# A depthwise causal filter: one of its four pieces moved to TensorE as diagonal matmuls

### What does this kernel compute?

```python
def _causal_conv(x, dw, pw):            # x: X_high.real (29 per chunk) or X_high.imag
    xc = x.reshape(B * nc, L, D).transpose(0, 2, 1)
    xp = jnp.pad(xc, ((0, 0), (0, 0), (KS - 1, 0)))                 # KS = 7
    y = jax.lax.conv_general_dilated(xp, dw, window_strides=(1,), padding='VALID',
            dimension_numbers=('NCH', 'OIH', 'NCH'), feature_group_count=D)
    y = jax.nn.gelu(y, approximate=False)
    y = jnp.einsum('ncl,oc->nol', y, pw)
    ...
A_high = jax.lax.complex(H_r * g, H_i * g) + X_high                 # g: a gate per chunk, channel
```

### Which lines change?

The third piece (second half of the channels, real part, `N_PE = 2`) is taken from ScalarE's first tap and from VectorE's list. VectorE builds seven 128x128 diagonal matrices once, each with one tap's coefficients on the diagonal, and TensorE multiplies them with the shifted input, all seven adding up in one PSUM bank; two banks alternate. The matmuls for batch i+1 stand at the start of the round of batch i. The GELU of this piece reads PSUM.

```diff
+        conv_ps = [ctx.enter_context(nc.psum_tensor(f"h_conv_ps{n}", [P, 512], F32)) for n in range(2)]
+        diagonal = sb("diagonal", [P, TAPS, P])
...
-        NV = NP_ - 1
+        NV = NP_ - 2
+        N_PE, N_POOL = NP_ - 2, NP_ - 1
+        ON_ACT = [n for n in range(NP_) if n != N_PE]
+        NA = len(ON_ACT)
...
-                        for n in range(NP_):
+                        for n in ON_ACT:
                             need(act, act_done, (i - 1) * NP_ + n + 1)
                             first_tap(i + 1, 1 - par, n)
...
+                            elif n == N_PE:
+                                act.wait_ge(convolved, i + 1)
...
-                            act.activation(act_f[:, k, lo:hi], filt[:, par, k, lo:hi], ACT.Gelu).then_inc(act_done, 1)
+                            src = conv_ps[par][:, 0:hi - lo] if n == N_PE else filt[:, par, k, lo:hi]
+                            act.activation(act_f[:, k, lo:hi], src, ACT.Gelu).then_inc(act_done, 1)
...
+                k, r = PIECES[N_PE]
+                for t in range(TAPS):
+                    dve.tensor_scalar(diagonal[:, t, :], ident[:, :], taps[:, r, k, t:t + 1], None, ALU.mult
+                                      ).then_inc(diagonal_ready, 1)
...
+                def convolve(b, par):
+                    need(pe, act_done, b * NP_ + (N_PE + 1 - 2 * NP_))
+                    for t in range(TAPS):
+                        src, acc, tap = piece(b, par, N_PE, t)
+                        k, r = PIECES[N_PE]
+                        lo, hi = columns(r)
+                        ins = pe.matmul(conv_ps[par][:, 0:hi - lo], diagonal[:, t, :], src, start=(t == 0), stop=(t == TAPS - 1))
+                    ins.then_inc(convolved, 1)
+
+                pe.wait_ge(diagonal_ready, TAPS)
+                convolve(0, 0)
+
                 def slot(i, at, par):
+                    if at is None or at + 1 < B:
+                        convolve(i + 1, 1 - par)
```

More of the change, by code:

```diff
@@ L315, in mix_high @@
         inverted = sem("inverted")
+        diagonal_ready = sem("diagonal_ready")
+        convolved = sem("convolved")
         added = sem("added")
@@ L355, in slot @@
                     if exists(at, 0):
-                        pool.wait_ge(tap0_done, i * NP_ + NP_)
+                        pool.wait_ge(tap0_done, i * NA + NA)
                         for t in range(1, TAPS):
-                            src, acc, tap = piece(i, par, NV, t)
+                            src, acc, tap = piece(i, par, N_POOL, t)
                             pool.wait_ge(product_ready, i * (TAPS - 1) + t)
@@ L375, in products @@
                     for t in range(1, TAPS):
-                        src, acc, tap = piece(b, par, NV, t)
+                        src, acc, tap = piece(b, par, N_POOL, t)
                         need(act, pool_step, b * (TAPS - 1) + (t + 1 - TAPS))
@@ L418, in filter_batch @@
                             if t == 1:
-                                dve.wait_ge(tap0_done, b * NP_ + n + 1)
+                                dve.wait_ge(tap0_done, b * NA + n + 1)
                             else:
```

### Where does the old version spend its time?

How to read it: one execution, slowest core, us unless ns; L and a number is a source line. 1 busy time by engine, 2 the same in 40 slices (tenths; PEclk the granted TensorE clock), 3 DMA queues, 4 the chain that set the end, 5 groups by cost and what they waited for, 6 DMA issues and landing times. The chain is left out here.

```text
span 2477.7 us, 49238 instructions
## 1 busy us (share of the span) xinstructions
PE 2182.4 (88%) x15501; PEld 1041.0 (42%) x15501; DVE 1836.3 (74%) x5634; ACT 1254.5 (51%) x2587; POOL 675.0 (27%) x700
## 2 busy tenths in 40 slices
PE   4456699949999994899999999999999985999998
PEld 4445547735555551233333333333333322555554
DVE  7799825548888874777777778778777745887886
ACT  2254415513333331577777777777777761333332
POOL 5443202213343331111111111111111101333433
PEclk8778899979999996899999999999999996999999
DMA  6000000030000000111111111111111101000000
GB/s 211 0 1 0 0 0 1 1 133 1 0 0 0 0 1 23 45 45 45 44 42 43 40 43 41 45 42 44 45 45 45 41 6 35 26 17 25 17 25 26
DMA packets 87016, 77.22 MB, mean 31 GB/s; under 512 B 32447, under 2 KB 77215, under 8 KB 86191
## 3 DMA queue, kind: packets, MB, share of 16 engines
q1 hardware_dynamic: 86838, 75.00, 10.2%
HBM read 49.21 MB, written 25.73 MB: 30 GB/s over the span
## 5 line engine op out<-in xcount | busy, mean ns | idle before, releaser
L1293 DVE CUSTOM_DVE_ANT_0 b_biased<-b_s_ps,b_bias_tab 128x512 bf16<-128x512 f32 x1024 | 666.1, 688 | 213.2 <-PE b_s_ps L1425 191.1
L1197 ACT ACTIVATE b_probsT<-b_t_ps,b_s_unscale 128x512 f32<-128x512 f32 x1024 | 645.9, 683 | 245.4 <-PE b_t_ps L1445 239.2
L1711 ACT ACTIVATE part_f<-experts__f,gscaled_f 128x256 f32<-128x256 f32 x512 | 214.6, 470 | 445.7 <-PE experts__f L1939 445.7
L1939 PE MATMUL experts__f<-w_hi_f,xT_hi_f 128*128 128x512 f16 x1024 | 390.7, 382 | 0.0
L1939 PE MATMUL experts__f<-w_lo_f,xT_hi_f 128*128 128x512 f16 x1024 | 390.6, 381 | 0.0
L1939 PE MATMUL experts__f<-w_hi_f,xT_lo_f 128*128 128x512 f16 x1024 | 390.1, 381 | 0.0
L1666 POOL TENSOR_TENSOR pair_f<-part_f 128x512 f32<-128x512 f32 x128 | 167.8, 1311 | 452.9 <-ACT part_f L1711 452.9
L1136 POOL TENSOR_TENSOR b_parts<-b_xn,b_zero 128x512 f16<-128x512 f32 x64 | 67.5, 1054 | 819.1 <-ACT b_xn L1181 661.1
L1462 PE MATMUL b_o_ps<-b_probsT,b_v_sb 128*32 128x512 f32 x2048 | 272.7, 604 | 16.0 <-DVE b_o_tok L1324 14.8
L1818 DVE SCALAR_TENSOR_TENSOR acc_f<-experts__f,gscaled_f,acc_f 128x256 f32<-128x256 f32 x384 | 185.8, 484 | 102.9 <-PE experts__f L1939 91.3
L1425 PE MATMUL b_s_ps<-b_k_stacks,b_q_stacks 48*128 48x512 f16 x1024 | 203.0, 393 | 32.7 <-DMA b_k_stacks<-b_probsT 21.7
(11 more groups left out here) (201 smaller groups left out, 3400.8 us busy)
## 6 DMA issues: line engine op xcount, KB each, us to landing
b_q_stacks<-b_q_parts SPq DMA_DIRECT2D x384, 32.0 KB, 1.8
b_k_stacks<-b_k_parts SPq DMA_DIRECT2D x384, 32.0 KB, 1.8
xres<-in_x_dram SPq DMA_DIRECT2D x16, 512.0 KB, 4.3
b_q_parts<-b_parts SPq DMA_DIRECT2D x32, 256.0 KB, 2.0
b_k_parts<-b_parts SPq DMA_DIRECT2D x32, 256.0 KB, 2.0
out_dram<-xres SPq DMA_DIRECT2D x16, 512.0 KB, 2.9
b_bias_tab<-b_ext SPq DMA_DIRECT2D x1, 4352.0 KB, 14.1
w_f<-in_few_dram SPq DMA_DIRECT2D x2, 2048.0 KB
```

The costliest lines, as they stand in the source:

```text
L1197: act.activation(probsT[:, kt, 2 * hp + e, :], bank(t_ps, e, t)[:, :], ACT.Exp, scale=s_unscale[:, 0:1]).then_inc(exp_done, 1)
L1293: dve.tensor_tensor_reduce(out=biased[:, t % 2, e, :], in0=bank(s_ps, e, t)[:, :], in1=bias_tab[:, window * S:(window + 1) * S], scale=1.0 ...
L1711: act.activation(part[:, j % 2, e - 4, :], main[n][:, h * D:(h + 1) * D], ACT.Copy, scale=gscaled[:, par, j, e:e + 1]).then_inc(scalar_fre ...
L1939: ins = pe.matmul(main[n][:, :], xs[:, par, j, k, :], ws[:, k, n * 512:(n + 1) * 512], start=(m == 0), stop=(m == 3 * KD - 1))
```

### What were the times without the change?

| what | before |
|---|---|
| time, median of 3 (lowest to highest) | 2478.38 us (2477.27 to 2478.7) |
| the profiled execution: own time, span | 2479.51 us, 2477.7 us |
| whole span: PE, DVE, ACT, POOL busy | 88%, 74%, 51%, 27% |
| 133.96 to 300.00 us: PE, DVE, ACT, POOL busy | 115.28, 162.07, 84.77, 60.82 us of 166.04 |
| the same stretch, clock granted to TensorE | 0.84 of full speed |

### Faster or slower?

Change in run time: -0.74%.

| what | before | after |
|---|---|---|
| time, median of 6 runs each (lowest to highest) | 2478.54 us (2475.83 to 2479.64) | 2460.69 us (2458.2 to 2461.76) |
| ratio after to before, 95% interval | | 0.9926 (0.9914 to 0.9937) |
| the profiled execution: own time, span | 2479.51, 2477.7 us | 2461.76, 2460.0 us |
| start of the first mix | 133.96 us | 139.02 us |
| second to 15th mix, 13 rounds | 141.02 to 289.23, 11.40 us each | 148.01 to 272.32, 9.56 us each |

What follows compares the result with a forecast made beforehand. The prediction took the loop of ScalarE and TensorE as the limit of the stage's rounds. 23 us from 13 rounds and some 3 from the first batch's filtering make 26, less a little: 2453 us, range 2445 to 2466.

Steps and rivals of the forecast that it cites:

- main step: High-frequency filter and mix stage: new matmuls fill TensorE's idle time, its clock stays higher, 13 rounds save 23 us.
- the start of the stage: First batch's filtering, bound by VectorE: some 3 us shorter, the seven diagonals already taken off.
- the loop of ScalarE and TensorE: Rounds of the stage: ScalarE waits for transposes, TensorE for GELUs; this loop sets the round, 11.40 us each before.
- the new matmuls take 2.9 us: TensorE, each round: 14 passes at the fast pace take 2.9 us, filling the 3.46 us of idle.
- TensorE keeps its higher clock: Mix matmuls of each round: with the idle time filled, every mix takes 3.3 us.
- a round becomes 9.6 us: Rounds of the stage: 4.55 us plus the longer of 4.9 and 5.05; 13 rounds save 1.8 each, 23 us.
- VectorE comes to 8.3 us a round: VectorE in each round: loses 6 of 18 filter operations a batch, 3.1 us, and stays below the loop.
- The way to a slower kernel: Rounds with TensorE at its lower clock: 14.5 us each, kernel near 2515 us; slower by over 0.2%: chance 0.03.

### Why the prediction held in its main step, and where two of its terms missed

The forecast was 2453 us, in a range of 2445 to 2466; measured were 2460.69 us, from 2478.54. The gain was 17.9 us of the 25 forecast. The time fell into the range with one term wrong by 10 us, the start of the stage: 3 us were to be gained there and 7.0 were lost. The range was wide enough for that, and the last mix, which the forecast left out, gave back 1.5 us. That the time lies inside the range says nothing for that term.

The main cause of the gain is TensorE's clock. Before, TensorE idled 3.46 us in nearly every round of the stage, and its granted clock over the 13 full rounds was 0.85; the mix matmuls behind the pause took anything from 3.3 us (all at 2.4 GHz) to 6.0 (nearly all at 1.2), 4.76 on average. After, TensorE idles 0.25 us there, the granted clock is 1.00 and each mix takes 3.34 us. That is 1.42 of the 1.84 us by which a round became shorter; the other 0.42, by subtraction, is the first tap taken from ScalarE. With seven such matmuls added to the kernel before, their result unused and no work taken from any engine, the granted clock was 1.00, the rounds fell from 11.40 to 10.10 us and the kernel took 2468.5 us. With the lighter work of VectorE and ScalarE but without the matmuls from the third batch on, the granted clock was 0.81, the rounds were 11.59 us and the kernel took 2487.9, some 5 us of it from the later start of the stage. The Trainium skill, "TensorE: Matmul & The Clock Gate", section "HAM oscillation — how this bites in real kernels", describes the pattern: an engine that waits between short bursts is throttled again in the waits and starts each burst cold. The traces agree in part: the granted clock was 0.85 with the pauses and 1.00 without, but not every burst started cold, for three of the mixes behind a pause of 3.46 us took 3.34 us.

Point by point:

- That the loop of ScalarE and TensorE, and not the almost fully busy VectorE, sets the round: right. It was read from who waits. In the 13 rounds before, all of ScalarE's waits were for the transposes and none for a filter result, so taking work from VectorE could not shorten the loop, and the run that took away only this work and ScalarE's first tap, without new matmuls in the rounds, did not shorten it.
- That the new matmuls take 2.9 us and fit into the idle time: right, 2.96 us.
- That TensorE keeps its higher clock: right, from the second mix on: the granted clock of the 13 rounds was 1.00.
- That a round becomes 9.6 us and 13 rounds save 23 us: 9.56 us and 23.9.
- That VectorE comes to 8.3 us a round, 3.1 less: missed in size. It was busy 118.3 of the 124.3 us of the 13 rounds, 9.1 us a round. GpSimd's additions per round are the same as before, and while they run one of VectorE's filter operations takes 0.8 to 0.9 us in place of 0.45; with fewer operations a larger part of them falls into that time, and their mean rose from 0.56 to 0.62 us. It cost nothing, because the loop still was longer, but only 0.5 us a round was left.
- The step that failed: "The first batch's filtering, bound by VectorE, becomes some 3 us shorter." The first mix came 5.06 us later instead, and the second another 1.93 us: 7.0 us lost where 3 were to be gained. VectorE was indeed done with the first batch sooner, but it ran on into the second without a pause, and GpSimd, which adds up the fourth piece, could not finish its first addition until VectorE stopped: 9.04 us in place of 0.90. The GELUs stood behind it. With waits added for VectorE in the first two batches, and nothing else changed, this addition took 0.97 us, the first mix started at 132.25 us and not at 139.02, and the kernel took 2454.2 us. The 1.93 us have a part of their own: the matmuls for the third batch now stand ahead of the second mix, and with such matmuls alone added to the kernel before the second mix also came 1.6 us later behind the first. The size was too large as well: even with the waits the first mix came only 1.7 us before that of the kernel before, not 3, and the second 0.9 us.

The forecast had the contention of VectorE and GpSimd only as a price per operation, inside the mean of VectorE's filter operations, and it is that only where they take turns. The Trainium skill, "SBUF — State Buffer", section "SBUF: two separate sides", says that VectorE, in an operation with two inputs from SBUF, and GpSimd share a port pair that goes to one of them for a whole instruction, while the other is blocked. The turns of 0.8 us agree with it, but the traces go further: GpSimd was held up through 23 of VectorE's instructions in a row, not only through the one that was running. What decides between turns and a full lockout is open. In the kernel before, the same engines began at nearly the same moment, VectorE had no pause there either, and they took turns; later in that kernel, from 135.79 us on, one addition took 4.46 us too. No run here was made on it. What ends a lockout shows in three places. The addition of 9.04 us ended 0.51 us after the last filter operation of VectorE's run, and so did the one of 4.46 us, where VectorE went over to the gate's multiplications, which read TensorE's results in PSUM. The one of 0.97 us, in the kernel with the added waits, ended 0.51 us after the operation behind which VectorE waited.

The way to a slower kernel that was named, TensorE at its lower clock all the same, did not come about: of the mixes only the first ran at it (6.35 us), and before it part of the first 28 new passes (8.40 us, where twice 2.96 would be 5.9). The seven diagonals, 1.46 us of VectorE at the start, are not the cause of the late first mix, since the kernel with the added waits has them as well. But they are not free: VectorE's first filter operation starts at 122.53 us and not at 121.29, some 0.4 us of it because the work before was later, and what that cost was not measured by itself.

### What carries over to other kernels?

Before taking work off the busiest engine, follow the waits around the round: an engine that is 98% busy need not set the pace (VectorE did not here), and a TensorE that idles a third of the round may pay for it with a lower clock when it starts again, which shows as one group of matmuls with durations from one to nearly two times the shortest. Work moved into such idle time pays in the matmuls behind it, and dummy matmuls there are a cheap test of how much. Where GpSimd works beside VectorE, look at the longest GpSimd instruction and not at the mean, for a run of VectorE operations without a pause can hold it up for its whole length (it did in one place and not in another), and a single wait can cost less than it saves.

### What did the runs show of the hardware that was not expected?

- A GpSimd addition of 128x224 fp32, 0.66 us at the median, took 9.04 us beside 24 filter operations of VectorE that followed each other every 0.37 us, and 0.97 us once VectorE paused for 0.55 us after the first two. The same addition took 0.91 us with 28 matmul passes running and VectorE in turns with it.
- Slightly shorter idle times of TensorE did not raise its clock: with pauses of 3.04 us a round the granted clock was 0.81, with 3.46 us it was 0.85. Only with the pause filled, down to 0.25 us or to 0.7 to 1.0, it was 1.00.
- With the pauses of 3.04 us the mixes settled, after the first rounds, in turns of 5.03 and 6.3 to 6.4 us, and with 3.46 us in turns of 3.34, 6.0 and 4.8 us: the same pauses in every round, other shares of the lower clock.
